# x transposed on VectorE and through DRAM instead of on TensorE, and the tail's router and LoRA products in unsplit float32 behind reordered base tiles

**Profiler page.** How to read it: one execution, slowest core, us unless ns; L and a number is a source line. 1 busy time by engine, 2 the same in 40 slices (tenths; PEclk the granted TensorE clock), 3 DMA queues, 4 the chain that set the end, 5 groups by cost and what they waited for, 6 DMA issues and landing times.

```text
span 836.1 us, 13267 instructions
## 1 busy us (share of the span) xinstructions
PE 822.1 (98%) x4204; PEld 700.1 (84%) x4204; DVE 490.2 (59%) x918; ACT 426.1 (51%) x1057; POOL 349.7 (42%) x224
## 2 busy tenths in 40 slices
PE   6999999999999999999999999999999999999988
PEld 5888888888888888888888888888888888888866
DVE  6666656763443325656555666556555666668854
ACT  6567676676676655544444444444444444444110
POOL 0354544654465552434434444344434444342322
PEclk9999999999999999999999999999999999999999
DMA  8655555668555575776666666666566666744002
GB/s 305 198 170 152 163 153 152 174 184 264 171 156 173 166 216 152 229 209 207 187 198 199 195 208 186 180 191 176 178 197 188 190 184 184 223 142 148 14 26 76
DMA packets 147198, 147.60 MB, mean 177 GB/s; under 512 B 10960, under 2 KB 109392, under 8 KB 146768
## 3 DMA queue, kind: packets, MB, share of 16 engines
q1 hardware_dynamic: 147152, 147.02, 58.0%
HBM read 94.55 MB, written 52.43 MB: 176 GB/s over the span
## 4 chain that ended last, share of the span: by engine, by line
PE 96%; DVE 3%; issue 0%; DMA 0%; ACT 0%; SPq 0%; DVEq 0%
PE Sb L1496 7%; PE Ab L1507 7%; PE Sb L1348 7%; PE Sb L1350 7%; PE Sb L1349 7%; PE Vb L1339 4%; PE Vb L1340 4%; PE Vb L1341 4%; PE Ob L1339 4%; PE Ob L1341 4%; PE Ob L1340 4%; PE Kb L1339 4%; PE Kb L1340 4%; PE Kb L1341 4%; PE Ab L1348 3%; PE Ab L1350 3%
## 5 line engine op out<-in xcount | busy, mean ns | idle before, releaser
L528 POOL TENSOR_TENSOR bm<-bias,maskneg 128x512 f32<-128x512 f32 x64 | 83.6, 1307 | 174.7 <-DVE s_sb L1064 174.7
L750 ACT ACTIVATE p_exp<-s_sb,negmax 128x128 f32<-128x128 f32 x256 | 99.8, 391 | 76.9 <-DVE negmax L1066 76.9
L491 POOL TENSOR_TENSOR w_lo<-w_raw,w_hi 128x1280 fp32r<-128x1280 f32 (+1 forms) x29 | 86.9, 2995 | 118.3 <-ACT w_hi L620 118.3
L620 ACT ACTIVATE A_hi<-Ab 128x512 fp32r<-128x512 f32 x64 | 38.2, 597 | 163.5 <-PE Ab L1507 163.5
L1064 DVE TENSOR_TENSOR s_sb<-Sb,bm 128x512 f32<-128x512 f32 x62 | 42.8, 691 | 122.9 <-PE Sb L1496 122.9
L620 ACT ACTIVATE U<-Sb 128x512 f32<-128x512 f32 x90 | 53.9, 599 | 66.0 <-PE Sb L1350 65.5
L519 POOL TENSOR_TENSOR o_lo<-o_raw,o_hi 128x512 fp32r<-128x512 f32 x32 | 52.4, 1638 | 45.0 <-ACT o_hi L620 45.0
L1507 PEld LDWEIGHTS Ab<-pT,V 128*128 128x128 f32 x512 | 66.9, 191 | 5.0
L620 ACT ACTIVATE w_hi<-w_raw 128x512 fp32r<-128x512 f32 (+2 forms) x67 | 60.0, 899 | 21.2 <-PE Kb L1350 8.5
L1348 PE MATMUL Sb<-t_hi,w_lo 128*128 128x512 f32 x180 | 70.1, 389 | 0.0
L1350 PE MATMUL Sb<-t_hi,w_hi 128*128 128x512 f32 x180 | 70.0, 389 | 0.0
(11 more groups left out here) (278 smaller groups left out, 2119.5 us busy)
## 6 DMA issues: line engine op xcount, KB each, us to landing
qk_units<-unit_out SPq DMA_DIRECT2D x128, 256.0 KB, 2.9
qk<-qk_units SPq DMA_DIRECT2D x64, 512.0 KB, 4.6
p_rows<-p_blocks SPq DMA_DIRECT2D x64, 256.0 KB, 2.4
pT<-p_rows SPq DMA_DIRECT2D x256, 64.0 KB, 3.0
w_raw<-wqk SPq DMA_DIRECT2D x31, 512.0 KB, 4.1
v_raw<-wv SPq DMA_DIRECT2D x32, 256.0 KB, 4.0
o_raw<-wo SPq DMA_DIRECT2D x32, 256.0 KB, 3.8
stage<-ctxT SPq DMA_DIRECT2D x8, 256.0 KB, 5.2
```

The lines of the kernel that those rows point to most:

```text
L491: pool.tensor_tensor(w_lo[:, n % 2, first:5, :], w_raw[:, n % 2, first:5, :], f32(w_hi[:, n % 2, first:5, :]), ALU.subtract).then_inc(w1_l ...
L528: pool.tensor_tensor(bm[:, :, :], bias4[:, q, :, :], maskneg[:, b:b + 1, :].broadcast_to([P, HU, S]), ALU.add).then_inc(bm_done, 1)
L620: act.activation(dst, src, ACT.Copy).then_inc(done, 1)
L750: last = act.activation(p_exp[:, i, :], s_sb[:, i, :], ACT.Exp, bias=negmax[:, i:i + 1], accum_out=rowsum[:, i:i + 1])
```

**Timings so far.**

| what | before |
|---|---|
| median of 3 runs | 839.34 us (838.26 to 839.46) |
| profiled execution: time / span | 837.85 us / 836.1 us |
| granted TensorE clock, mean | 0.998 |
| busy: PE, DVE, ACT, POOL | 822.1, 490.2, 426.1, 349.7 us |
| share of PE in the chain that ended last | 96% |
| start to start of two 512-column products, undisturbed | 0.23 us |
| PE busy in 100 to 140 us / in 780 to 837 us | 40.00 of 40 us / 48.80 of 57 us |
| VectorE block transpose of 128x512 (x64), mean | 711 ns |
| DMA | 147.60 MB, mean 177 GB/s |

**Computes.**

```python
x = x + tanh(g_xattn) * xattn(layernorm(x), ctx, mask)    # rmsnorm(h) @ w_q.T, ctx @ w_k.T, ctx @ w_v.T,
                                                          # softmax(q k + bias), attn @ w_out.T, + h
y = layernorm(x)
base_out = y @ base_W.T + base_b
logits = y @ router_W.T + router_b                        # 15 logits
w = top-8 probabilities of softmax(logits), summed by expert
h = y @ A[e].T                                            # 8 experts x rank 16 = 128 columns
x = x + tanh(g_ffn) * (base_out + 2 * (h * w) @ B)
```

**Patch.** In the first phase VectorE transposes x by 32x32 blocks; SyncE stores the blocks to x_rows in DRAM and loads them back in four transfers; ScalarE and VectorE take the high and low part from SBUF. Tiles 0 to 4 are normed in jobs 5 to 9, tiles 5 and 6 in job 10 and tile 7 in job 11, and taken out two jobs later. In the tail ScalarE makes an unsplit copy of the transposed y, and lora_and_router makes 4 float32 products a tile instead of 12. The order of TensorE's calls changes.

```diff
+            x_blocks, xT = sb_a("x_blocks", [P, 2, Q32, DC, 32]), sb_a("xT", [P, 2, Q32, DC, 32])
-        unused = sb("unused", [P, 2, D])
+        y_cols01 = sb("y_cols01", [P, 2, DC, S])
+        y_cols23 = sb("y_cols23", [P, 2, DC, S])
+        NORMED = {5: (0,), 6: (1,), 7: (2,), 8: (3,), 9: (4,), 10: (5, 6), 11: (7,)}
...                                                      SyncE
+            def store_x(j):
+                reached(sp, ld_xT[j % 2], 16 * Q32 * (j // 2))
+                sp.wait_ge(xb_done, j + 1)
+                sp.dma_start(x_rows[j % 2, :, :, :]..., x_blocks[:, j % 2, :, :, :]...).then_inc(x_stored, 16)
+            def load_x(j):
+                sp.wait_ge(x_stored, 16 * (j + 1))
+                reached(sp, x_lo_done, j - 1)
+                for k in range(Q32):
+                    sp.dma_start(xT[32 * k:32 * k + 32, j % 2, :, :, :]...,
+                                 x_rows[j % 2, :, k, :]...).then_inc(ld_xT[j % 2], 16)
             for n in range(JOBS + 1):
                 if 0 < n and n + 2 < JOBS:
                     load_w(n + 2)
+                if NORMED.get(n - 1):
+                    load_x(NORMED[n - 1][-1])
...
                 if n < JOBS:
                     store(R11, n)
+                for j in NORMED.get(n, ()):
+                    store_x(j)
+                    if j != NORMED[n][-1]:
+                        load_x(j)
                 if n < PLAIN:
                     store(R21, n)
...                                                      ScalarE
             def x_evict(j):
-                act.wait_ge(xt_psum, j + 1)
+                act.wait_ge(ld_xT[j % 2], 16 * Q32 * (j // 2 + 1))
...
             def y_hi(j):
                 act.wait_ge(f_yt, j + 1)
+                reached(act, f_rl, j - 3)
+                act.activation(y_cols[j % 4], yT_bank[j]..., ACT.Copy).then_inc(f_ycols, 1)
                 high(c_columns(c_hi, j), yT_bank[j].rearrange("p (c n) -> p c n", c=DC), f_yhi)
...
-                if 6 <= n < 6 + B:
-                    x_evict(n - 6)
+                for j in NORMED.get(n - 2, ()):
+                    x_evict(j)
...                                                      VectorE
+            def x_transpose(j):
+                dve.wait_ge(xn_done, j + 1)
+                reached(dve, x_stored, 16 * (j - 1))
+                dve.transpose(x_blocks[:, j % 2, :, :, :]..., xn_at[j % BH]...).then_inc(xb_done, 1)
...
-                if 6 <= n < 6 + B:
-                    x_tile_lo(n - 6)
+                for j in NORMED.get(n - 2, ()):
+                    x_tile_lo(j)
...
-                if 5 <= n < 5 + B:
-                    normed(n - 5)
+                for j in NORMED.get(n, ()):
+                    normed(j)
+                    x_transpose(j)
...                                                      TensorE
-            def x_transpose(j):
...
-                for c in range(DC):
-                    last = pe.transpose(xT_bank[:, c * P:(c + 1) * P], xn_at[j % BH][:, c * P:(c + 1) * P],
-                                        ident[:, :])
-                last.then_inc(xt_psum, 1)
             def lora_and_router(j):
-                pe.wait_ge(f_w_lo, 1)
                 if j == 0:
+                    pe.wait_ge(ld_lora, 16)
                     pe.wait_ge(s_done, UNITS)
                 if j == BH:
                     pe.wait_ge(f_hw, 1)
-                pe.wait_ge(f_ylo, j + 1)
+                pe.wait_ge(f_ycols, j + 1)
                 for c in range(DC):
-                    last = product(RL[j % BH // 2][:, j % 2, :], c_tile(c_hi, j, c), c_tile(c_lo, j, c),
-                                   loraR_hi[:, c, :], loraR_lo[:, c, :], c == 0, c == DC - 1)
-                if j % 2:
-                    last.then_inc(f_rl, 1)
+                    last = pe.matmul(RL[j % BH // 2][:, j % 2, :], y_cols[j % 4][:, c, :], loraR_all[:, c, :],
+                                     start=c == 0, stop=c == DC - 1)
+                last.then_inc(f_rl, 1)
...
-                if 5 <= n < 5 + B:
-                    x_transpose(n - 5)
...
             y_transpose(6)
+            base(2)
             hw_transpose(0)
-            base(2)
-            lora_out(0)
-            lora_out(1)
+            base(3)
+            for j in range(BH):
+                lora_out(j)
             y_transpose(7)
-            lora_and_router(4)
-            lora_and_router(5)
-            base(3)
-            lora_out(2)
-            lora_out(3)
-            lora_and_router(6)
-            lora_and_router(7)
+            for j in range(BH, B):
+                lora_and_router(j)
             base(4)
             base(5)
             hw_transpose(1)
```

More of the change, by code:

```diff
@@ L52, in build @@
 def build(nc, x, ctxT, mask, g_xattn, g_ffn, bias, lnw, wqk, wv, wo, baseT, base_b, loraR, router_b,
-          lora_B, expert_map, qk_units, p_rows, out):
+          lora_B, expert_map, qk_units, p_rows, x_rows, out):
     with ExitStack() as ctx:
@@ L140, in build @@
         A_hi, A_lo = sb("A_hi", [P, 2, HU, S], F32R), sb("A_lo", [P, 2, HU, S], F32R)
+        y_cols23 = sb("y_cols23", [P, 2, DC, S])
+        y_cols = [t[:, k, :, :] for t in (y_cols01, y_cols23) for k in range(2)]
         v_raw, v_hi, v_lo = [v_raw0, v_raw1], [v_hi0, v_hi1], [v_lo0, v_lo1]
@@ L146, in build @@
         base_raw, w_base_hi, w_base_lo = o_raw0, o_hi0, o_lo0
-        loraR_raw, loraR_hi, loraR_lo = (v[:, 0:2, :].rearrange("p c n -> p (c n)")[:, 0:DC * RW].rearrange(
-            "p (c n) -> p c n", c=DC) for v in (v_raw0, v_hi0, v_lo0))
+        loraR_all = v_raw0[:, 0:2, :].rearrange("p c n -> p (c n)")[:, 0:DC * RW].rearrange("p (c n) -> p c n", c=DC)
         loraB_raw, w_loraB_hi, w_loraB_lo = v_raw0[:, 2, :], v_hi0[:, 2, :], v_lo0[:, 2, :]
@@ L192, in build @@
         mean_done, scale_done, centred_done = sem("mean_done"), sem("scale_done"), sem("centred_done")
-        hidden_done, xn_done, xt_psum, xev_done = (sem(n) for n in ("hidden_done", "xn_done", "xt_psum", "xev_done"))
+        hidden_done, xn_done, xb_done, xev_done = (sem(n) for n in ("hidden_done", "xn_done", "xb_done", "xev_done"))
+        x_stored, ld_xT = sem("x_stored"), [sem("ld_xT0"), sem("ld_xT1")]
         x_hi_done, x_lo_done = sem("x_hi_done"), sem("x_lo_done")
@@ L213, in build @@
         f_stat, f_rstd, f_y = sem("f_stat"), sem("f_rstd"), sem("f_y")
-        f_yt, f_yhi, f_ylo = sem("f_yt"), sem("f_yhi"), sem("f_ylo")
+        f_yt, f_ycols, f_yhi, f_ylo = sem("f_yt"), sem("f_ycols"), sem("f_yhi"), sem("f_ylo")
         f_rl, f_lg, f_chain, f_exp = sem("f_rl"), sem("f_lg"), sem("f_chain"), sem("f_exp")
@@ L239, in build @@
         C11, C12, C22 = Vb[:, :], Ob[:, :], Ob[:, :]
-        xT_bank = QP[:, :]
         ct_raw = [xn[:, 0:2, :], xn[:, 2:4, :], ct_more[:, 0, :, :], ct_more[:, 1, :, :]]
@@ L258, in x_columns, with by_block, x_exchanged @@
             return t[:, 0:2, :, b].rearrange("p k c n -> p (k c) n") if j < BH else t[:, 2, :, b]
-        def x_columns_psum(j):
-            chunks = xT_bank.rearrange("p (c n) -> p c n", c=DC)
-            return chunks if j < BH else chunks[:, 2:4, :]
+        def by_block(columns):
+            return columns.rearrange("p c (i r) -> p c i r", i=Q32)
+        def x_exchanged(j, kept):
+            chunks = xT[:, j % 2, :, :, :].rearrange("p i c r -> p c i r")
+            return chunks[:, 2:4, :, :] if kept and j >= BH else chunks
+        NORMED = {5: (0,), 6: (1,), 7: (2,), 8: (3,), 9: (4,), 10: (5, 6), 11: (7,)}
         def c_tile(t, j, c):
@@ L367, in _ @@
             sp.dma_start(emap[:, :], expert_map.broadcast_to([P, NR])).then_inc(ld_small, 16)
+            def store_x(j):
+                reached(sp, ld_xT[j % 2], 16 * Q32 * (j // 2))
+                sp.wait_ge(xb_done, j + 1)
+                sp.dma_start(x_rows[j % 2, :, :, :].rearrange("p j n -> p (j n)"),
+                             x_blocks[:, j % 2, :, :, :].rearrange("p j c r -> p (j c r)")).then_inc(x_stored, 16)
+            def load_x(j):
+                sp.wait_ge(x_stored, 16 * (j + 1))
+                reached(sp, x_lo_done, j - 1)
+                for k in range(Q32):
+                    sp.dma_start(xT[32 * k:32 * k + 32, j % 2, :, :, :].rearrange("q i c r -> q i (c r)"),
+                                 x_rows[j % 2, :, k, :].rearrange("(i q) n -> q i n", i=Q32)).then_inc(ld_xT[j % 2], 16)
             for n in range(JOBS + 1):
@@ L448, in group @@
                         sp.wait_ge(v_done, LAST)
-                        sp.dma_start(loraR_raw, loraR).then_inc(ld_lora, 16)
+                        sp.dma_start(loraR_all, loraR).then_inc(ld_lora, 16)
                         sp.dma_start(loraB_raw, lora_B).then_inc(ld_loraB, 16)
@@ L558, in step @@
                     split_wo_lo(g + 1, 1 - q, 0)
-                if last and b == 3:
-                    late_low(0, loraR_lo, loraR_raw, loraR_hi)
                 if last and b == 4:
-                    late_low(1, w_loraB_lo, loraB_raw, w_loraB_hi)
```

(37 more changed lines are left out.)

**After the run.** Run time stayed within half a per cent, down by 0.34%.

| what | before | after |
|---|---|---|
| median | 839.23 us (837.79 to 840.01, 14 runs) | 836.48 us (834.79 to 837.51, 14 runs) |
| ratio after / before | | 0.9966 [0.9959, 0.9974] |
| profiled execution: time / span | 837.85 / 836.1 us | 836.87 / 835.1 us |
| busy PE, DVE, ACT | 822.1, 490.2, 426.1 us | 817.7, 505.8, 428.5 us |
| share of PE in the chain that ended last | 96% | 87% |

The kernel became faster by 2.75 us, a third of the 8.8 us forecast. (The heading of rows 1 says job 5; by their time they are the transposes of tile 4 in job 9. No number changes.)

What follows compares the result with a forecast made beforehand. The prediction took TensorE to bound the kernel in first phase and tail. It summed 839.3 - 3.5 (transposes) + 0.4 (job 10) - 5.7 (tail) = 830.5 us, with a range of 828.5 to 834.5.

Steps and rivals of the forecast that it cites:

- the x half: First phase: eight tiles of transposes off TensorE give back 3.5 us; little waiting expected, 0.4 us charged in job 10.
- That TensorE bounds the kernel in both places: First phase and tail: TensorE is busy 98% of the span and carries 96% of the chain of waits.
- Eight tiles of transposes: First phase: each x tile's four transposes cost TensorE 0.44 us beyond ordinary products; eight tiles give back 3.5 us.
- 0.4 us for job 10: First phase: job 10 gets two tiles on VectorE, charged at 0.4 us.
- the router and LoRA-A products of one tile: Tail: twelve split products take 1.36 us, four unsplit ones about 0.99, saving 0.37 us a tile.
- That tiles 0 to 3 gain nothing: Tail: their saving is eaten, as TensorE already idles 3.87 us on VectorE at the transpose of the routed products.
- base(2), moved into that wait: Tail: base(2) fills idle time ahead of the transpose, saving about 4.2 us; tiles 4 to 7 save 1.5; together 5.7.
- The rival: SyncE queue, jobs 5 to 12: x loads hold back unit buffers, 1.5 us a job, 12 us, time 842; slower given 0.03.

**Why the prediction was wrong: the x half was charged 0.4 us and cost 5.8.**

The main cause: taking x's transposes off TensorE gave its 3.5 us back, but the work that replaced them lengthened VectorE's queue ahead of a sum of each job (C12, made on VectorE). ScalarE waits for that sum before it takes the snapshot U of a PSUM bank, and TensorE waits for U. That half of the change alone made the kernel slower, 842.07 us against 838.92, while the tail half alone took it to 833.81 us. With only C12 moved ahead of the x work in VectorE's queue, the whole change took 831.8 us instead of 836.48. That the kernel became faster at all, as forecast, is the tail's doing.

- That TensorE bounds the kernel in both places: right. In the first phase, though, the engines that feed it had less slack than I took for granted.
- Eight tiles of transposes hold TensorE for 0.44 us each, 3.5 us in all: right within a tenth. Before, the jobs with a transpose are 10.00 us apart, by the starts of the sum C11, and those without 9.52, a difference of 0.48 us, 3.8 us in all.
- That the VectorE transpose, the store and the loads in their place cause little waiting, as they have two jobs of some 10 us to land, with 0.4 us for job 10, which gets two tiles: this step failed. I asked whether x would arrive in time, and it did: ScalarE took it out with no wait. I did not ask what stands behind the new work in VectorE's queue. The low part of x, which read PSUM in 0.42 to 0.69 us, now reads SBUF only and runs until GpSimd's low part of the weights is done, 2.5 us; norm and block transpose (0.74 + 0.71 us), twice in job 10, come after; there C12 starts 7.63 us behind C11, the sum before it, instead of 4.37, and TensorE stops for 1.6 us at the next use of U. Over the jobs 5.7 us of gaps opened between TensorE's products. I had the rows for VectorE's share of busy time, 59%, and no row of its order within a job.
- Tail: that the router and LoRA-A products of one tile cost 1.36 us split in float32r and 0.99 unsplit: right, 0.96 measured. That tiles 0 to 3 gain nothing, because TensorE then waits for VectorE at the transpose of the routed products, hw_transpose(0): right, this came 0.1 us earlier, counted from the start of the tail.
- That base(2), moved into that wait, and the cheaper products of tiles 4 to 7 give 5.7 us: nearly, 5.86 us up to base(4), less 0.6 us for the second hw_transpose, which now waits for VectorE; 5.1 us by the run with the tail alone. The stretch of before with a granted clock of 0.57 behind the wait is gone.
- The rival, that loads of x in SyncE's queue hold back the stores of units, 1.5 us a job and 12 us in all: not so. With the whole change ScalarE waited for a unit's store twice, 0.40 and 1.16 us. TensorE stopped behind such a store once, for 1.3 us, in the kernel with C12 moved; that the x transfers caused it is not shown.

The sum with the terms as the two profiled executions show them: 839.3 - 3.5 + 5.8 - 5.4 = 836.2 us; measured 836.48. By the medians with the x half alone its cost is larger, 3.15 + 3.5 = 6.6 us.

What is not settled: how the 5.8 us divide between the new transposes, the second norm in job 10 and the low part of x that now waits for GpSimd. With C12 moved between that low part and the norms the kernel took 831.89 us, so the wait for GpSimd is harmless where C12 comes right behind it; no run took only one of the parts away. Of the 5.8 us, 1.1 to 1.4 are not brought back by moving C12 ahead; the gaps left in that kernel are 1.5 us, behind the store just told.

**What to carry to other kernels.**

When work moves from the bounding engine to one that is 59% busy, read that engine's queue within the stage: which operation stands behind the new work, who waits for it, and how late it may be. Here 3.3 us of lateness in one sum of a 10 us job cost more than TensorE was given, and moving that sum ahead of work nobody needs yet brought most of it back, 4.4 to 4.7 us, without a change to the work. And look at where operands come to lie: an input that moves from PSUM to SBUF can tie an operation to GpSimd.

**What the runs showed of the hardware.**

- The low part of x (512 columns) took 0.69 us with one input in PSUM, though GpSimd was at a subtraction of 2.96 us meanwhile; 0.68 us with both inputs in SBUF and GpSimd idle; and 2.51 us with both in SBUF and GpSimd at a subtraction of 2.95 us.
- After idle times of TensorE of 3.87 and 2.32 us the granted clock of the next 4 us was 0.57 on average, and 0.59 after 3.86 us in the kernel with the x half alone, so most of it at the lower level (1.2 of 2.4 GHz); after 1.57 and 1.61 us it stayed at 1.00. The low clock cost about 0.2 us a product while it lasted (starts 0.43 us apart instead of 0.23).
- Identical instructions at the start can end up to 2.6 us apart between kernels (C11 of job 2 lies 0.05 us earlier to 2.58 us later than in the kernel before), as early loads arrive sooner or later. Two traces have to be aligned behind the start before they are compared.
